# Loads of the second mixture's block loop, divided anew between SyncE and ScalarE

## The edit

SyncE issues all four weight loads of a group and no rows; ScalarE issues the load of rows instead of the fourth weight, behind the store. The wait for the scatter moves with the rows, from SyncE to ScalarE, so that SyncE waits only for the part's table before its weights. The products wait on one semaphore for the weights where there were two.

```diff
--- before.py
+++ after.py
@@ -2843,7 +2843,6 @@
     ALL = group0[-1]
     FILLS = -(-(max(CUT2) * LC) // P)
     SPANS = -(-BLOCKS // TT)
-    BY_ACT = 1
     with Core(nc, "moe2x") as c:
         wr = c.sb("wr", [P, E])
         yield [(wr[:], Wr)]
@@ -2892,7 +2891,7 @@
             c.sem(n) for n in ("shifted", "odds_ready", "owner_ready", "owner_turned", "table_ready"))
         sw_in, sh_up, sh_silu, sh_ready, shy_done, shy_read = (
             c.sem(n) for n in ("sw_in", "sh_up", "sh_silu", "sh_ready", "shy_done", "shy_read"))
-        rows_in, w_in, w_in_act = ([c.sem(f"{n}{r}") for r in range(RING)] for n in ("rows_in", "w_in", "w_in_act"))
+        rows_in, w_in = ([c.sem(f"{n}{r}") for r in range(RING)] for n in ("rows_in", "w_in"))
         stored = [c.sem(f"stored{p}") for p in range(2)]
         rows_turned, xT_ready, up_done, silu_done, hid_ready, y_done, y_read, y_ready = (
             c.sem(n) for n in ("rows_turned", "xT_ready", "up_done", "silu_done", "hid_ready", "y_done", "y_read", "y_ready"))
@@ -2958,17 +2957,13 @@
             def load(n):
                 h, r = part_of(n), n % RING
                 if n >= RING:
-                    sp.wait_ge(rows_turned, n - RING + 2)
-                sp.dma_start(rows[r][:], slots_in[ts(n, G * P), :].rearrange("(b p) d -> p b d", p=P)).then_inc(rows_in[r], 16)
-                if n >= RING:
                     sp.wait_ge(y_done, n - RING + 2)
-                for b in range(BY_ACT, G):
+                for b in range(G):
                     e = sp.value_load(table[0:1, h, bass.ds((n - group0[h]) * G + b, 1)], min_val=0, max_val=E - 1)
                     sp.dma_start(w[r][:, b, :], W[ts(e, 1), :, :].rearrange("o d f -> d (o f)")).then_inc(w_in[r], 16)
 
             for h in range(PARTS2):
                 sp.wait_ge(table_ready, h + 2)
-                sp.wait_ge(scattered[h], 16 * len(tiles(h)) * TOP)
                 for n in groups(h):
                     load(n)
 
@@ -3065,8 +3060,7 @@
             def up(n):
                 p, r = n % 2, n % RING
                 pe.wait_ge(xT_ready, n + 2)
-                pe.wait_ge(w_in[r], 16 * (G - BY_ACT) * (n // RING + 1) + 1)
-                pe.wait_ge(w_in_act[r], 16 * BY_ACT * (n // RING + 1) + 1)
+                pe.wait_ge(w_in[r], 16 * G * (n // RING + 1) + 1)
                 if n >= 2:
                     pe.wait_ge(hid_ready, n)
                 for b in range(G):
@@ -3140,11 +3134,11 @@
 
             def load(n):
                 h, r = part_of(n), n % RING
+                if n == group0[h]:
+                    act.wait_ge(scattered[h], 16 * len(tiles(h)) * TOP)
                 if n >= RING:
-                    act.wait_ge(y_done, n - RING + 2)
-                for b in range(BY_ACT):
-                    e = act.value_load(table[0:1, h, bass.ds((n - group0[h]) * G + b, 1)], min_val=0, max_val=E - 1)
-                    act.dma_start(w[r][:, b, :], W[ts(e, 1), :, :].rearrange("o d f -> d (o f)")).then_inc(w_in_act[r], 16)
+                    act.wait_ge(rows_turned, n - RING + 2)
+                act.dma_start(rows[r][:], slots_in[ts(n, G * P), :].rearrange("(b p) d -> p b d", p=P)).then_inc(rows_in[r], 16)
 
             def nonlinear(n):
                 p = n % 2
```

## The program it belongs to

```python
def _L2_ffn_ref(hidden_states, Wr, sWg, sWu, sWd, Wg, Wu, Wd):
    import jax, jax.numpy as jnp
    import numpy as np
    E = 64
    K = 6
    NS = 2
    D = 128
    F = 128

    def _swiglu_ffn(x, wg, wu, wd):
        return jax.nn.silu(x @ wg) * (x @ wu) @ wd
    B, S, d = hidden_states.shape
    x = hidden_states.reshape(-1, d)
    N = x.shape[0]
    shared = jnp.zeros_like(x)
    for e in range(NS):
        shared = shared + _swiglu_ffn(x, sWg[e], sWu[e], sWd[e])
    logits = x @ Wr
    probs = jax.nn.softmax(logits, axis=-1)
    top_w, top_i = jax.lax.top_k(probs, K)
    top_w = top_w / jnp.sum(top_w, axis=-1, keepdims=True)
    gate = jnp.zeros((N, E), dtype=x.dtype).at[jnp.arange(N)[:, None], top_i].set(top_w)
    routed = jnp.zeros_like(x)
    for e in range(E):
        routed = routed + _swiglu_ffn(x, Wg[e], Wu[e], Wd[e]) * gate[:, e:e + 1]
    out = (shared + routed + x).reshape(B, S, d)
    return out
```

## Where the time went without the edit

| | us |
|---|---|
| median of 3 runs | 2326.38 (2321.43 to 2328.9) |
| the profiled execution, its own time | 2318.58 |
| its span in the profile | 2317.1 |
| TensorE busy in the span | 1686.2 (73%) |
| VectorE busy | 934.8 (40%) |
| ScalarE busy | 717.3 (31%) |
| GpSimd busy | 593.0 (26%) |
| block loop: first issue of weights to last | 1465.3 to 1748.3 |

### One profiled run, no edit

The page is one execution under the profiler, slowest core; times in us unless marked ns, Lnnn a source line. Parts: engine busy times, 40 slices in busy tenths (PEclk is TensorE's granted clock), DMA queues, the critical chain, the costliest instruction groups (busy, mean ns, idle before and its releaser), DMA issues. The chain is left out here.

```text
span 2317.1 us, 36812 instructions
## 1 busy us (share of the span) xinstructions
PE 1686.2 (73%) x11081; PEld 1193.5 (52%) x11081; DVE 934.8 (40%) x2528; ACT 717.3 (31%) x1791; POOL 593.0 (26%) x718
## 2 busy tenths in 40 slices
PE   3699996275797553999347756878787848987693
PEld 2355553132364343999334444677674314646683
DVE  1156663655353342222387565322453311642100
ACT  0345553023553200444102300222224324650051
POOL 0000000000010142222460037760762730211324
PEclk8789997686855655999758855999998979555596
DMA  1290000320000202777210001799994100000282
GB/s 39 92 273 1 2 2 10 113 98 1 5 2 4 59 19 57 221 226 227 84 35 1 8 21 45 245 343 303 306 369 142 44 19 1 2 1 9 101 255 77
DMA packets 252803, 223.69 MB, mean 97 GB/s; under 512 B 26179, under 2 KB 230693, under 8 KB 252568
## 3 DMA queue, kind: packets, MB, share of 16 engines
q1 hardware_dynamic: 184242, 149.49, 21.5%
q0 software_dynamic: 19712, 40.01, 5.5%
q10 hardware_dynamic: 48704, 32.38, 4.5%
HBM read 165.26 MB, written 57.44 MB: 96 GB/s over the span
## 5 line engine op out<-in xcount | busy, mean ns | idle before, releaser
L2940 POOL DMA_INDIRECT slots_in<-moe2x_xtok,moe2x_slot x144 | 149.9, 1041 | 84.1 <-issue 43.6
L3074 PE MATMUL moe2x_bank<-moe2x_xT,moe2x_w 128*128 128x128 f32 x1056 | 139.1, 287 | 40.7 <-issue 37.9
L3074 PEld LDWEIGHTS moe2x_bank<-moe2x_xT,moe2x_w 128*128 128x128 f32 x1056 | 128.1, 198 | 49.5 <-issue 36.5
L1782 PE MATMUL expert_y_ps<-expert_w,expert_hid 128*90 128x128 f32 x1024 | 122.4, 273 | 0.0
L1814 ACT ACTIVATE expert_hid<-expert_hid_ps,moe_b1T 128x180 f32<-128x180 f32 x256 | 84.0, 411 | 121.5 <-PE expert_hid_ps L1770 121.5
L1782 PEld LDWEIGHTS expert_y_ps<-expert_w,expert_hid 128*90 128x90 f32 x1024 | 113.2, 158 | 0.1
L3297 DVE COPY moe2x_xT<-moe2x_bank 128x512 f32<-128x512 f32 x66 | 45.6, 691 | 156.3 <-PE moe2x_bank L3062 156.3
L567 POOL TENSOR_TENSOR h<-h,lstm_h1T 128x64 f32<-128x64 f32 x45 | 20.9, 464 | 341.4 <-DVE lstm_h1T L543 341.4
L282 ACT ACT_TABLE_LOAD x12 | 15.4, 1283 | 289.0 <-PEq L80 289.0
L2950 POOL DMA_INDIRECT moe_got<-slots_out,moe_slot_back x72 | 77.5, 1076 | 91.0 <-DMA slots_out<-moe2x_y 69.3
L2798 POOL DMA_INDIRECT moe_got<-slots_out,moe_slot_back x72 | 77.7, 1079 | 73.8 <-SPq L60 52.2
(11 more groups left out here) (573 smaller groups left out, 3890.1 us busy)
## 6 DMA issues: line engine op xcount, KB each, us to landing
moe2x_w<-in_L_ffn_W SPq DMA_DIRECT2D x198, 192.0 KB
expert_w<-in_L_ffn_w SPq DMA_DIRECT2D x128, 256.0 KB, 3.5
slots_in<-zeros SPq DMA_DIRECT2D x1, 16896.0 KB, 61.9
moe2x_rows<-slots_in SPq DMA_DIRECT2D x66, 256.0 KB, 6.4
slots_out<-moe2x_y ACTq DMA_DIRECT2D x66, 256.0 KB
moe2x_w<-in_L_ffn_W ACTq DMA_DIRECT2D x66, 192.0 KB
sink_gates<-gate_rows SPq DMA_DIRECT2D x6, 1920.0 KB, 8.1
experts_w<-in_L_ffn_W SPq DMA_DIRECT2D x16, 514.0 KB
```

The costliest lines, as they stand in the source:

```text
L1782: mm = pe.matmul(out, hid[p][:, f, s * HC:(s + 1) * HC], w2[g][:, f, :], start=(f == 0), stop=(f == HID - 1))
L2940: pool.indirect_dma_start(out=slots_in, out_offset=bass.IndirectOffsetOnAxis(ap=slot[:, j, t:t + 1], axis=0), in_=xtok[:, j, :], in_offset ...
L3074: mm = pe.matmul(up_ps[p][f][:, b * P:(b + 1) * P], w[r][:, b, f * P:(f + 1) * P], xT[p][:, b * P:(b + 1) * P], start=True, stop=True)
```

## On the chip

The kernel now needs 1.2% more time.

| | before | after |
|---|---|---|
| median of 4 runs, us | 2325.39 (2321.43 to 2328.9) | 2354.03 (2349.73 to 2356.79) |
| ratio, with 95% interval | | 1.0122 (1.0099 to 1.0145) |
| span of the profiled execution, us | 2317.1 | 2355.3 |
| weights of group 5, first issue, us from the start | 1484.60 | 1480.15 |
| last issue of weights | 1748.3 | 1788.0 |

The kernel became 28.6 us slower. The two profiled executions lie 38.2 us apart, more than the medians: that of before (2318.58 us) was shorter than every timed run of its kernel, that of after (2356.79 us) the longest of its four. All of that difference lies in the block loop. The mean granted clock of TensorE was 0.763 of full speed against 0.770.

What follows compares the result with a forecast made beforehand. SyncE's issues bound the second mixture's block loop: 60 steps of 4.4 us end at 1747 against 1746, plus 2 to 3 us for one long stop and about 3 us of held issues, about +6 us: 2332 us, range 2318 to 2344.

Steps and rivals of the forecast that it cites:

- the limit and the cost of a group: Second mixture's block loop: SyncE's issues set the pace; four weights cost it 4.36 us a group, about 4.4 with wait.
- the start: Start of the block loop: five groups of weights in early, first products about as before, SyncE at group 5 about 1483.
- the holds: Block loop: issues held while DMA engines were full, about 3 us in all, fewer than before because the floor spaces them.
- where the loop slows: Block loop where it ran at 3.9 us a group and 370 GB/s, as from 1703 to 1743: must slow down.
- The rival that was named: Block loop: 0.6 us per group are bytes; 3.9 MB loaded ahead save some 11 us, 2317 us; faster by over 0.3%: 0.16.

## Review

### Why the prediction was wrong

**The main cause.** The block loop goes at the pace of one engine's instruction chain. Each weight load costs SyncE a table read, its bounds check and the issue, 1.09 us undisturbed. Three weights and a load of rows made 3.74 us in the shortest step of the kernel before; four weights make 4.37 in the shortest step after. Over 60 steps that is 60 x 0.63 = 38 us. The measured mean step grew by 0.71 us, from 4.36 to 5.07, as about 8 us more of held instructions came on top and some waits fell away; group 5 began 4.4 us earlier, and the last weight left 39.7 us later (1788.0 against 1748.3). The rows that left SyncE were the cheap load, since they read no table. Shown by three runs: with the fourth weight alone given back to ScalarE the kernel took 2302.6 us (ratio 0.993 to the kernel before, where the change gives 1.0122); with one table read a group instead of four, the same bytes on the same queue, 2305.1 us (0.9936); and one idle table read a group added to the kernel before made it 1.0119 times as long, as slow as the change did.

**Right: the limit and the cost of a group.** The forecast said that SyncE's issues set the pace and that four weights cost it at least 4.36 us, about 4.4 with the wait. The shortest step measured after is 4.37 us. The direction was right only in the likeliest time of 2332 us: slower and no change had the same chance, 0.42 each.

**Right: the start.** The early weights were said to gain little, because ScalarE reaches its first load of rows only at 1468 us. It did at 1468.18; SyncE took up group 5 at 1480.15, against 1483 forecast and 1484.60 before, so the start gained 4.4 us.

**Wrong: the holds.** A held instruction is one that takes longer than it does undisturbed. The forecast took the 0.6 us by which a group of the kernel before exceeded its shortest possible step for issues held up by full DMA engines, and concluded that a slower chain would be spaced out enough to need only 3 us of them. Measured were 37.5 us in the loop, 0.6 us a group, against about 29 us before: the holds grew. Before, 20 of the 29 us were table reads and not issues, and part of the 0.6 us were waits for buffers, 9.4 us in all. Half the bytes left 27 us of holds, with the DMA engines at 0.70 to 0.88 of their time and 192 to 249 GB/s. The holds come on top of the chain at either traffic; the longer chain does not absorb them. What the trace shows of them is a rhythm: 31.4 of the 37.5 us fell on reads that SyncE began 0.3 to 1.35 us after ScalarE began its issue of rows, 61 of 61 such reads, about one a group. With four reads a group in an unbroken chain, one falls there in almost every group. All this is from one profiled execution of each kernel.

This term, held instructions at 3 us, is the step that failed: it was too small by about 34 us. The forecast had the first weight of group 65 leave at 1747 us before waits and holds; with 3.1 us of waits, 37.5 us of holds and a start 2.9 us better than assumed it comes to 1784.7, and it left at 1784.2, 38 us later than before. The profiled executions differ by 38.2 us. The medians differ by 28.6, since the profiled execution of before was 7 us shorter than its median and that of after 3 us longer. The measured 2354.03 us lie outside the range of 2318 to 2344.

**Wrong for the same reason: where the loop slows.** The forecast named as the place the stretches at 3.9 us a group and 370 GB/s, as from 1703 to 1743 (SyncE issued there at 4.12 us a group). The loop slowed down everywhere: from 1583 to 1623, where no gather or scatter runs, the rate fell from 298 to 270 GB/s and the share of the DMA engines from 0.98 to 0.89. SyncE's chain was continuous there too; its waits for weight buffers in the kernel before were 6.5 us in total.

**The rival that was named.** Weights loaded ahead were to save bytes in a loop bound by bytes, for 2317 us. Bytes are not the limit at this pace: with half of each weight's columns loaded the kernel still took 1.007 times as long as the kernel before, where the change has 1.0122, and what the five groups loaded ahead gain is within the 4.4 us of the start.

The Trainium skill, "DMA: Bandwidth & Descriptors", section "Issuing engines are not separate DMA queues", says that issuing from several engines saves only the sequencer's time to initiate a DMA, "which is usually small relative to the DMA itself". The first half agrees with this case: the gain of sharing the weights is sequencer time. The second half holds for one load by itself, as a load of rows took 0.52 us to issue and 5.0 us from issue to landing, but not for the rate of this loop, where loads overlap: a load of 192 KB takes SyncE 1.09 us to prepare and issue and, at the 370 GB/s that the loop reached, 0.53 us of the engines' rate.

The Trainium skill, "Perfetto Trace Analysis", section "What "DMA-bound" means", names as one such bound the issuing engine whose track is solid with DMA slices. The trace agrees in part: SyncE's queue was continuous, with 244 issues in 308.17 us and 3.1 us of waits, but the issues proper were only 0.33 of each 1.09 us. The Trainium skill adds there that large descriptors are what matters then. The runs don't bear that out for this loop: halving the weights' packets left an issue at 333 ns in the median, rows in packets four times as large gained nothing (ratio 1.0122), and at the same packets three table reads a group fewer, or one more, moved the loop.

**What stays open.** What holds SyncE's table reads. It isn't the number of packets of the rows (37 us with 512 or 128 a load; with the store's packets cut to a quarter as well 29 us in the one profiled execution, and no gain in the timed runs). Half the weights' bytes took away about 10 us. Where three reads in four are taken away it shows on the issues instead (25 of 28 us). The holds keep to a fixed time behind ScalarE's store and rows, 61 of 61 reads in the changed kernel and 54 of 57 with half the bytes, but no run took these two issues away. That they are the cause is not shown.

### What to carry to other kernels

Cost the issuing engine's work per load, not per byte: where the address comes from a table, the read and its check are about half of the 1.09 us (one more read lengthened the step by 0.54 us), and the load without one is the cheap one to move: with the rows moved and the weights left as they were, the kernel took 0.993 of its time. If the timeline of a queue is continuous and its waits for buffers are near zero, expect what is added to its chain to be added to the loop (0.54 of 0.57 us a group here), whatever the DMA share says (0.98 here). Carry the holds that a trace shows on such a chain over in full, unless a run has shown what they wait for.

### What the runs showed of the hardware beyond expectation

A DMA share near one was no proof that the engines were the limit. The lines give the stretch, the busy time of PE, PEld, DVE, ACT and POOL, the granted clock, the DMA share and GB/s. These are a stretch of the kernel before and one of the run with the fourth weight back on ScalarE:

```profile
1583.00:1623.00 40.00, 31.82 (x255) 30.50 (x254) 12.42 (x20) 11.03 (x19) 0.00 (x0) 0.96 0.98 298
```

```profile
1503.00:1543.00 40.00, 33.39 (x273) 30.83 (x272) 13.10 (x20) 11.04 (x20) 30.56 (x32) 1.00 1.09 373
```

The first moved 298 GB/s at a share of 0.98, the second 373 at 1.09; the traffic is not quite the same, as GpSimd scatters in the second.

And in the loop of the changed kernel one in three of SyncE's reads of a small table is held, 80 of 243, for 0.4 us in the median and over 0.7 us in one held read of ten; with half of the weights' bytes it is about as often, 71 of 243, for 0.3 us. Which reads are held goes with their time behind ScalarE's issues: all 61 that began 0.3 to 1.35 us after its issue of rows, and 19 of the other 182. ScalarE's own reads of that table took 282 ns in the median in the kernel before, and 638 ns with the rows issued between the store and the read.
